# One plan of products and layer 0 for all chunks of a CIN tower, with one buffer of common rows

**Profile.** The page is one execution under the profiler, slowest core; times in us unless marked ns, Lnnn a source line. Parts: engine busy times, 40 slices in busy tenths (PEclk is TensorE's granted clock), DMA queues, the critical chain, the costliest instruction groups (busy, mean ns, idle before and its releaser), DMA issues.

```text
span 725.6 us, 12270 instructions
## 1 busy us (share of the span) xinstructions
PE 652.9 (90%) x2622; PEld 470.5 (65%) x2622; DVE 509.0 (70%) x1177; ACT 481.9 (66%) x1730; POOL 491.2 (68%) x465
## 2 busy tenths in 40 slices
PE   0099799999999999999999999999999999989998
PEld 0056467676667676767687676767767676768563
DVE  3246688879687878787853888878787979774700
ACT  2136577778687878777735777787877878784602
POOL 5857577888687878788744787878787755553500
PEclk9999999999999999999999999999999999999979
DMA  8561434331515151515150050413233230002000
GB/s 203 122 128 20 100 58 91 72 73 28 117 27 117 25 117 25 116 27 117 27 116 2 10 115 12 101 26 79 47 68 56 48 69 4 2 4 79 0 1 0
DMA packets 65767, 44.44 MB, mean 61 GB/s; under 512 B 49563, under 2 KB 58062, under 8 KB 63860
## 3 DMA queue, kind: packets, MB, share of 16 engines
q1 hardware_dynamic: 54610, 39.35, 24.3%
q0 software_dynamic: 5120, 1.29, 2.1%
q10 hardware_dynamic: 6002, 3.39, 1.9%
HBM read 40.78 MB, written 1.94 MB: 59 GB/s over the span
## 4 chain that ended last, share of the span: by engine, by line
PE 73%; issue 8%; DVE 6%; POOL 5%; DMA 4%; SPq 3%; ACT 1%; DVEq 0%; POOLq 0%; ACTq 0%
PE a_ps L518 28%; PE d_ps L518 19%; PE quad_ps L488 11%; PE g_ps L546 5%; PE quad_ps L559 5%; POOL emb L213 3%; DVE x2t L435 2%; DVE parts L423 2%; POOL parts L226 2%; DVE x_lo L399 1%; DMA x_rows<-emb 1%; SPq L319 1%; DMA emb<-tables_dram,rows_now 1%; DMA rows<-x_rows 1%; PE d_ps L619 1%
## 5 line engine op out<-in xcount | busy, mean ns | idle before, releaser
L688 ACT ACTIVATE parts<-a_ps,xt 128x128 f32<-128x128 f32 x1536 | 430.2, 391 | 145.1 <-PE a_ps L518 142.2
L226 POOL TENSOR_TENSOR parts<-parts 128x512 f32<-128x512 f32 x256 | 327.5, 1291 | 156.3 <-ACT parts L688 153.3
L423 DVE SCALAR_TENSOR_TENSOR parts<-d_ps,xt,parts 128x128 f32<-128x128 f32 x832 | 236.2, 344 | 98.4 <-PE d_ps L518 98.2
L518 PE MATMUL a_ps<-w_hi,x_hi 128*128 128x512 f32 x384 | 179.2, 467 | 2.3 <-DVE x_lo L399 1.7
L518 PE MATMUL a_ps<-w_hi,x_lo 128*128 128x512 f32 x384 | 153.5, 400 | 25.8 <-DVE x_lo L399 25.8
L213 POOL DMA_INDIRECT emb<-tables_dram,rows_now x160 | 153.9, 962 | 30.2 <-issue 21.7
L435 DVE TENSOR_REDUCE x2t<-parts 128x128 f32<-128x1280 f32 x64 | 156.9, 2451 | 2.0 <-POOL parts L226 2.0
L518 PE MATMUL a_ps<-w_lo,x_hi 128*128 128x512 f32 x384 | 152.1, 396 | 1.2 <-ACT xt L669 1.2
L488 PE MATMUL quad_ps<-products,w_sb 117*128 117x512 f32 (+1 forms) x224 | 116.5, 606 | 11.1 <-DVE products L394 11.1
L518 PE MATMUL d_ps<-w_hi,x_hi 128*128 128x512 f32 (+1 forms) x256 | 124.6, 487 | 0.0
L518 PEld LDWEIGHTS a_ps<-w_hi,x_lo 128*128 128x128 f32 x384 | 72.2, 188 | 49.0 <-DVE x_lo L399 32.4
(11 more groups left out here) (52 smaller groups left out, 286.1 us busy)
## 6 DMA issues: line engine op xcount, KB each, us to landing
shifted<-x_rows SPq DMA_DIRECT2D x48, 312.0 KB
shifted<-x_rows SPq DMA_DIRECT2D x48, 234.0 KB
diag<-xt SPq DMA_DIRECT2D x256, 4.9 KB
rows<-x_rows SPq DMA_DIRECT2D x48, 78.0 KB
emb<-tables_dram,rows_now POOLq DMA_INDIRECT x160, 2.4
g_sb<-w_dram ACTq DMA_DIRECT2D x3, 832.0 KB, 10.4
w_sb<-w_dram SPq DMA_DIRECT2D x7, 320.0 KB, 3.0
x_rows<-emb SPq DMA_DIRECT2D x32, 40.0 KB
```

What stands on the lines that cost most here:

```text
L226: nc.gpsimd.tensor_tensor(parts[:, i % 2, now:now + GF, :], parts[:, i % 2, now:now + GF, :], parts[:, i % 2, more:more + GF, :], ALU.add) ...
L423: nc.vector.scalar_tensor_tensor(now, d_ps[d % D_RING][:, H * at:H * (at + 1)], xt[:, u, i, j:j + 1], before, ALU.mult, ALU.add).then_inc( ...
L518: return nc.tensor.matmul(bank[:, 0:H * len(fields)], x[:, u, 128 * i:128 * (i + 1)], w[:, fields[0]:fields[-1] + 1, :].rearrange("p j h - ...
L688: last = nc.scalar.activation(parts[:, i % 2, 2 + GF * a + at, :], a_ps[(NA * i + a) % A_RING][:, H * at:H * (at + 1)], ACT.Copy, scale=xt ...
```

**Timings so far.**

| | before |
|---|---|
| median of 3 runs | 724.02 us |
| profiled execution, its own time | 727.37 us |
| its span | 725.6 us |
| PE (TensorE matmul) busy | 652.9 us, 90% |
| DVE (VectorE) busy | 509.0 us, 70% |
| ACT (ScalarE) busy | 481.9 us, 66% |
| POOL (GpSimd) busy | 491.2 us, 68% |
| one layer 0 product on DVE (mean of 112) | 679 ns |
| mean granted TensorE clock | 0.988 of full |

**Computes.**

```python
B, F0, D, H = 512, 39, 16, 128
e = stack([tbl_f[ids[:, f]] for f in range(39)], axis=1)         # (512, 39, 16)
Xi, res = e, []
for W, b in ((W0, b0), (W1, b1), (W2, b2)):
    Wr = W.reshape(H, F0, Fi)
    Xi = einsum('hjk,bjd,bkd->bhd', Wr, e, Xi) + b[None, :, None]
    res.append(Xi.sum(axis=2))
h = concatenate(res + [dense_ctx], axis=1)                       # (512, 400)
h = maximum(h @ W_top1 + b_top1, 0); h = maximum(h @ W_top2 + b_top2, 0)
y = h @ W_top3
```

**Change tried.** One set of tables serves all chunks. The seven products of chunk n + 1 are made within blocks 1 and 2 of chunk n, and the seven layer 0 matmuls are put at other groups, from (1,4) to (3,2). `rows3` has one buffer, and its copy into `rows_ps` is made in block 0 for chunk n + 1. x1_lo is made ahead of the reduction in block 3, and TensorE waits for x1_hi at group 8 of block 3 and for x1_lo in the first group of the next chunk. The loads of `shifted` are issued half by half behind `copy_diag`.

```diff
-L0_AT = {(1, 0): 0, (1, 3): 1, (1, 6): 2, (1, 9): 3, (2, 2): 4, (2, 5): 5, (2, 8): 6}
-LATE_L0_AT = {(1, 8): 0, (2, 0): 1, (2, 2): 2, (2, 5): 3, (2, 8): 4, (3, 0): 5, (3, 2): 6}
-TRANSPOSE_AT, FIRST_TRANSPOSE_AT = (0, 5), (1, 5)
-STORE_XT_AT, FIRST_STORE_XT_AT = (0, 4), (1, 4)
+L0_AT = {(1, 4): 0, (1, 9): 1, (2, 1): 2, (2, 4): 3, (2, 9): 4, (3, 1): 5, (3, 2): 6}
+TRANSPOSE_AT, STORE_XT_AT = (0, 5), (0, 4)
...
-NEXT_PRODUCTS_AT = {(2, 2): 0, (2, 3): 1, (3, 0): 2, (3, 3): 3}
-PRODUCTS_AT = {(0, 2): 4, (0, 3): 5, (1, 0): 6}
-FIRST_PRODUCTS_AT = {(1, 1): 0, (1, 2): 1, (1, 3): 2, (2, 0): 3, (2, 2): 4, (2, 3): 5, (3, 0): 6}
-SECOND_PRODUCTS_AT = {(0, 0): 0, (0, 2): 1, (0, 3): 2, (1, 0): 3, (1, 2): 4, (1, 3): 5, (2, 0): 6}
+PRODUCTS_AT = {(1, 0): (0,), (1, 2): (1,), (1, 3): (2,), (2, 0): (3,), (2, 2): (4,), (2, 3): (5, 6)}
...
-ROWS_AT, FIRST_ROWS_AT, SECOND_ROWS_AT = {(1, 4): 2}, {(1, 0): 1, (3, 4): 2}, {(2, 2): 2}
+ROWS_AT = (0, 5)
...
-        rows3 = sb("rows3", [PK, 2, CW])
+        rows3 = sb("rows3", [PK, CW])
...                                                  # sync engine, body
                 if loading:
                     write_x(n + 2, 1, 2)
                     load_xrow(n + 2)
-                    load_x(n + 2, u)
                 copy_diag(n, u, 1)
                 if last:
                     return
+                if loading:
+                    load_x(n + 2, 0)
+                    load_x(n + 2, 1)
                 if writing:
                     write_x(n + 3, 0, 2)
...                                                  # VectorE, body
                         add_group(n, u, i, d)
+                        if (i, d) == LOW_X1_AT and not last:
+                            low_x1(n + 1, 1 - u)
                         if d == REDUCE_AT and not (first and i == 0):
                             reduce_parts(n - (i == 0), (i - 1) % BLKS)
...
-                        if (i, d) == LOW_X1_AT and not last:
-                            low_x1(n + 1, 1 - u)
-                        for m, at in products_at:
-                            if (i, d) in at:
-                                multiply_l0(n + m, at[i, d])
+                        if not last:
+                            for t in PRODUCTS_AT.get((i, d), ()):
+                                multiply_l0(n + 1, t)
...                                                  # TensorE, layer1
                 elif ending:
-                    pe.wait_ge(x1_lo_ready, n + 2)
+                    pe.wait_ge(x1_hi_ready, n + 2)
+                elif i == 0 and g == 0:
+                    pe.wait_ge(x1_lo_ready, n + 1)
                 multiply(x1_lo, w1_hi, stop=True).then_inc(filled, 1)
...                                                  # TensorE, ahead of the first chunk
-            pe.wait_ge(x1_lo_ready, 1)
+            pe.wait_ge(x1_hi_ready, 1)
```

More of the change, by code:

```diff
@@ L277, in write_x, with load_x @@
                     write(FPG * (GATHERS - 1), GATHERS - 1, GATHERS, LAST_G)
-            def load_x(m, u):
-                all_written = value(32 * (m + 1))
-                first_multiplied, multiplied = value(QT * m - QT + FIRST_TILES), value(QT * m)
+            def load_x(m, half):
+                t0, t1 = ((0, FIRST_TILES), (FIRST_TILES, QT))[half]
+                all_written, multiplied = value(32 * (m + 1)), value(QT * (m - 1) + t1)
                 sp.wait_ge(written[0], all_written)
@@ L284, in load_x @@
                 if not is_zero(m):
[L286 to L297, removed]
+                    sp.wait_ge(products_ready, multiplied)
+                for s in reversed(range(SPT)):
+                    rows = slice(FIELDS * s, FIELDS * (s + 1))
+                    src = bass.AP(x_rows.tensor, m * XC + (s * QT + t0) * CW, [[CW, FIELDS], [CW, t1 - t0], [1, CW]])
+                    sp.dma_start(shifted[rows, t0:t1, :], src).then_inc(x_loaded[half], 16)
+                    if half == 0:
+                        src = bass.AP(x_rows.tensor, m * XC, [[CW, FIELDS], [1, CW]])
+                        sp.dma_start(rows3[rows, :], src).then_inc(x_loaded[half], 16)
             def load_xrow(m):
@@ L330, in _ @@
             load_x(0, 0)
+            load_x(0, 1)
             write_x(1, 0, 1)
@@ L333, in _ @@
             load_xrow(1)
+            load_x(1, 0)
             load_x(1, 1)
@@ L436, in reduce_parts, with body @@
                                         AX_X, ALU.add).then_inc(x2t_ready, 1)
-            def body(n, u, products_at, first=False, last=False):
+            def body(n, u, first=False, last=False):
                 for i in range(BLKS):
@@ L472, in _ @@
             low_x1(0, 0)
-            ahead = (1, PRODUCTS_AT), (2, NEXT_PRODUCTS_AT)
-            body(0, 0, [(1, FIRST_PRODUCTS_AT)], first=True)
-            body(1, 1, [(1, SECOND_PRODUCTS_AT), (2, NEXT_PRODUCTS_AT)])
+            body(0, 0, first=True)
+            body(1, 1)
             with dve.Fori(1, CHUNKS // 2 - 1) as h:
                 for u in range(2):
-                    body(2 * h + u, u, ahead)
-            body(CHUNKS - 2, 0, [(1, PRODUCTS_AT)])
-            body(CHUNKS - 1, 1, [], last=True)
+                    body(2 * h + u, u)
+            body(CHUNKS - 2, 0)
+            body(CHUNKS - 1, 1, last=True)
             reduce_parts(CHUNKS - 1, BLKS - 1)
@@ L565, in body @@
                 part = PART_AT.get(n) if isinstance(n, int) else None
-                l0_at = LATE_L0_AT if first or part is not None else L0_AT
-                transpose_at = FIRST_TRANSPOSE_AT if first else TRANSPOSE_AT
                 for i in range(BLKS):
                     for g in range(GROUPS):
-                        transposing = not last and (i, g) == transpose_at
-                        starting = not last and l0_at.get((i, g)) == 0
+                        transposing = not last and (i, g) == TRANSPOSE_AT
+                        starting = not last and L0_AT.get((i, g)) == 0
                         ending = not last and (i, g) == (BLKS - 1, GROUPS - 2)
@@ L581, in body @@
                             transposes(n + 1)
-                        if not last and (i, g) in l0_at:
-                            if part is not None and l0_at[i, g] == 0:
+                        if not last and (i, g) in L0_AT:
+                            if part is not None and L0_AT[i, g] == 0:
                                 pe.wait_ge(z3_stored, part + 1)
-                            layer0(n + 1, l0_at[i, g])
+                            layer0(n + 1, L0_AT[i, g])
                         if g_of:
@@ L669, in store_xt, with store_rows @@
                 nc.scalar.copy(xt[:, u, :, :], xt_ps.rearrange("p (i j) -> p i j", j=FIELDS)).then_inc(xt_ready, 1)
-            def store_rows(m, u):
+            def store_rows(m):
                 act.wait_ge(x_loaded[0], 16 * 2 * SPT * (m + 1))
@@ L675, in store_rows @@
                     act.wait_ge(products_ready, QT * m)
-                nc.scalar.copy(rows_ps[0:PK, :], rows3[:, u, :]).then_inc(rows_ready, 1)
+                nc.scalar.copy(rows_ps[0:PK, :], rows3[:, :]).then_inc(rows_ready, 1)
             def stage(n, u, i, a):
@@ L704, in store_z3, with body @@
                                      ).then_inc(z3_stored, 1)
-            def body(n, u, half, rows_at=ROWS_AT, first=False, last=False, half_before=None):
+            def body(n, u, half, first=False, last=False, half_before=None):
                 part = PART_AT.get(n) if isinstance(n, int) else None
@@ L710, in body @@
                         stage(n, u, i, a)
-                        if (i, a) in rows_at:
-                            store_rows(n + rows_at[i, a], (u + rows_at[i, a]) % 2)
+                        if (i, a) == ROWS_AT and not last:
+                            store_rows(n + 1)
                         if part is not None and (i, a) == STORE_Z3_AT:
                             store_z3(part)
-                        if (i, a) == (FIRST_STORE_XT_AT if first else STORE_XT_AT) and not last:
+                        if (i, a) == STORE_XT_AT and not last:
                             store_xt(n + 1, 1 - u)
@@ L737, in _ @@
                 nc.scalar.copy(w1_hi[:, j0:j1, :], w1_sb[:, j0:j1, :]).then_inc(w1_hi_ready, 1)
-            store_rows(0, 0)
+            store_rows(0)
             store_xt(0, 0)
@@ L743, in _ @@
             act.wait_ge(w1_lo_ready, 3)
-            body(0, 0, 0, FIRST_ROWS_AT, first=True)
-            body(1, 1, 0, SECOND_ROWS_AT)
+            body(0, 0, 0, first=True)
+            body(1, 1, 0)
             with act.Fori(1, HALF_CHUNKS // 2) as h:
@@ L753, in _ @@
                     body(2 * h + u, u, 1)
-            body(CHUNKS - 2, 0, 1, {})
-            body(CHUNKS - 1, 1, 1, {}, last=True)
+            body(CHUNKS - 2, 0, 1)
+            body(CHUNKS - 1, 1, 1, last=True)
             store_g(CHUNKS - 1, BLKS - 1, 1)
```

**Predicted.** TensorE was taken to bound the kernel from the first block to the MLP. 15 x (2 x 1.3 - 0.5) = 31.5 us, with start and chunk 8 about offsetting, took 724.0 to 755 us, range 740 to 762.

**Outcome.** Slower: a run takes 3.6% more time than it did.

The changed kernel takes 747.28 us (median of 10 runs, 745.33 to 751.38), the kernel before 721.96 us (median of 10 runs, 720.07 to 724.24). The ratio is 1.0355, 95% interval 1.033 to 1.0381: slower by 25.3 us. Ratios use fast runs alone; one run in the experiments, 713.71 us, was more than 1.5% above the fastest of its kernel and is left out of its ratio.

The account below looks back on a forecast made before the run.

Parts of the forecast that it names:

- Two products come late, 1.3 us each, in each of 15 chunks: Layer 0 at (1,9) and (2,9): products queued behind adds and the 2.43 us reduction stall TensorE 1.3 us each.
- The wait for x1_lo moves to x2t and gives back 0.5 of its 1.7 us: Block 3: g_block needs x2t, whose reduction now runs behind low_x1; only about 0.5 of 1.7 us comes back.
- Together 2.1 us per chunk: Net loss per chunk preparing a successor: two product stalls less the block 3 gain, 2 x 1.3 - 0.5 us.
- This in all 15 chunks that prepare a successor: Whole kernel: the same net loss in each of 15 chunks, 15 x (2 x 1.3 - 0.5) = 31.5 us.
- Chunk 0 counted like the others: First chunk: included among the 15 at the same net loss, 2 x 1.3 - 0.5 us, without a separate term.
- The start gives back about half a microsecond: Kernel start: about half a microsecond gained, since only the third matmul waits for x1_lo.
- Chunk 8 may lose half a microsecond at z3: Chunk 8 at z3: may lose as much as the start gives back, about half a microsecond.
- Tiles 0, 2, 3, 5 and 6, the loads, the rows copy and diag have slack: These tiles have a whole group or more of slack; loads, rows copy and diag have several us each.
- The other side: VectorE runs far enough ahead that nothing is late: Tiles 1 and 4 never late; only block 3's 7.5 us gain stays, 716.5 us; chance of faster 0.08.

**Why the prediction was right in its mechanism, and which sizes were off.**

The kernel went from 721.96 to 747.28 us, 25.3 us more; 755 had been forecast, within 740 to 762, as 724.0 (the median of three runs known then) and 31 us on top. The main cause is that products 1 and 4 of each chunk are made too late on VectorE: with only these two made one step earlier, the changed kernel took 702.6 and 703.1 us at the full granted clock instead of 745.3, 42.5 us less, and a chunk took 37.29 us instead of 40.16.

- *Two products come late, 1.3 us each, in each of 15 chunks.* Right in cause, place and number. Product 1 is queued behind group 4's adds, a 2.4 us reduction and group 6's adds, while TensorE needs it at group 9; product 4 repeats this in block 2. TensorE waited for products 28 times in 14 chunks (31.5 us), where in mid-kernel it had not waited for one before. From start to start each stall cost 1.42 us, 0.1 more than forecast; the 0.1 lies between the start of layer 0 and that of g, 0.96 us instead of 0.86.
- *The wait for x1_lo moves to x2t and gives back 0.5 of its 1.7 us.* Right in mechanism, undersized: 0.80 us per chunk. With x1's halves put back as they were a chunk took 0.79 us more and the kernel 9 to 11.5 us more. The forecast started x1_lo at the end of ScalarE's x1_hi in the old trace, 0.22 us after VectorE was free. In the new order x1_hi ended 0.10 us before x1_lo started, and VectorE's operations overlap by 0.08 us each.
- *Together 2.1 us per chunk.* Measured 2.06 (40.16 against 38.10 us from x1_lo to x1_lo). That the sum is so close is luck: the two errors cancelled.
- *This in all 15 chunks that prepare a successor.* Here the sum went wrong: it took each old chunk for the one that it had read. In the traces chunks 1 to 14 together took 578.8 us instead of 551.6, 27.2 more and not 14 x 2.06 = 28.8. The old trace had two waits in chunks 1 and 3 that the new one lacks: one of TensorE for the diag transfer (0.63 us) and one for ScalarE's scaling (0.56 us), with which these chunks took 38.94 and 38.96 us instead of 38.10. Which part of the change removed them was not tested.
- *Chunk 0 counted like the others.* It did not lose 2 us but gained, by about 3.3: the old tables for it, put back into the changed kernel, cost about 2.5 us (each of four clocks showed 2.3 to 2.8; the ratio to the kernel before did not separate it), and the move of x1's halves is worth another 0.8 there. The old plan of chunk 0 had waits of its own for ScalarE's xt (1.2 us) and for late products (0.6, 1.6, 0.3 and 1.1 us in the old trace), which the forecast did not count; the new one waits 3.1 and 1.1 us for products, the first behind a reduction that waits for GpSimd, which sat idle until 56 us for a DMA. Together with the other chunks that makes 27.2 - 3.3 = 23.9 us, where the medians show 25.3 and runs of equal granted clock 25.2 and 26.3; the rest of 1 to 2.5 us stays open.
- *The start gives back about half a microsecond.* Right, and a little more: before the first matmul of chunk 0 TensorE waited 0.94 us instead of 1.72.
- *Chunk 8 may lose half a microsecond at z3.* TensorE waited 0.2 us for it.
- *Tiles 0, 2, 3, 5 and 6, the loads, the rows copy and diag have slack.* Right in mid-kernel, where no wait for any of them appears.
- *The other side: VectorE runs far enough ahead that nothing is late.* It does not, and its average load does not show that: it is 68% busy, has long idle gaps, and is late twice per chunk all the same, because what stands ahead in its queue is a reduction of 2.4 us.

The move of x1's halves is a real gain, which the total hides: with the two products earlier, a chunk takes 37.29 us, 0.81 less than before the change.

**What to carry to other kernels.**

When work is moved nearer to its consumer, write down the engine's queue between the release and the moved operation and add it up against the consumer's own distance: here 5.7 us until the product was done against 4.4 us until TensorE wanted it, both counted from group 4's last matmul (220.67 in the changed kernel's trace). A product made up to a chunk or more ahead cost no wait in mid-kernel; the same one made half a block ahead cost 1.42 us, twice per chunk. When a wait disappears, look for the next consumer of the same queue before booking its length: 1.7 us of wait were worth 0.8, and in another order 0.60 us at g became 0.15 per chunk.

**What the runs showed of the hardware that was not expected.**

Short stretches of lower granted clock, in places that differ from profile to profile, decide differences of some microseconds. In the stages below, the MLP's first matmuls of the kernel before (686 to 700 us) and of the changed one (709 to 723 us), the columns are the stretch, its length, busy time and instructions of PE, PEld, DVE, ACT and POOL, granted clock, DMA share and GB/s:

```profile
686.00:700.00 14.00, 13.42 (x26) 4.41 (x25) 2.32 (x1) 0.49 (x2) 0.00 (x0) 0.63 0.00 0
```

```profile
709.00:723.00 14.00, 13.43 (x62) 7.54 (x62) 2.63 (x3) 0.49 (x2) 0.88 (x1) 1.00 0.01 1
```

The pairs of matmuls there took 2.08 us instead of 1.12, about the ratio of the two clock levels, 1.2 and 2.4 GHz, and the stage 4.9 us longer. TensorE was busy for 13.4 of the 14 us in both, and all the time from 688 to 696 us, where the granted clock was 0.50, so these rows do not show the cause of the drop.

In chunk 0, too, three kernels with the same tables there (the changed one, the one with x1's halves as before, the one with the reduction first) took 39.6, 41.3 and 44.1 us from x1_lo to x1_lo. TensorE waited for the first late product 3.1, 2.0 and 4.2 us, and right behind that wait, from 65 to 70 us, the granted clock was 0.67, 1.00 and 0.50. The second of them had 0.66 from 45 to 50 us instead, behind a wait of 1.7 us for x1_lo, where the other two had waited 0.9 us for x1_hi and had 1.00. The Trainium skill, TensorE: Matmul & The Clock Gate, section What's actually happening, says that the default state is the throttled one and activity releases it; the drops behind a wait agree with that, and the one in the MLP, with no wait above 0.3 us in the 5 us ahead of it, is not explained by it.
